# Upper parts split on GpSimd, tiles in batch order, and one more head of the last tile on ScalarE

## The chip, the cores and the metric

One Trainium2 chip, all 8 cores. Each core runs the same program on its own two batches of the 16; nothing is exchanged between cores. The metric is the device time in microseconds of the slowest core. On each core TensorE (PE), VectorE (DVE), ScalarE (ACT), GpSimd (POOL) and SyncE (SP, which only issues transfers here) run their own instruction queues in order and meet through semaphores.

## The reference

For x of shape (16, 256, 128) and a context of (16, 64, 128):

```python
x = x + xattn(layernorm(x), ctx)      # 16 heads of 8, softmax over 64 context rows, biases
h = layernorm(x)                      # then an RMS norm with norm_w
q = (h @ wq).reshape(B, T, 8, 2, 128)
sim = einsum('bthpd,hkpd->pbthk', q, keys)          # 8 heads, 2 lists of 32
# top 16 of each list, the 16 best of all sums s1[i] + s2[j] -> expert 32*i + j
hidden = gelu(h . expert_down[idx]) * relu(score)
x = x + sum over heads and the 16 kept of hidden * expert_up[idx]
```

There are 1024 experts. A head contributes only through the 16 pairs with the best sums, and only where the sum is above zero.

## The kernel before, in words

A core has two batches of 256 rows; a batch is two tiles of 128 rows, so there are four tiles: 0 and 1 of the first batch, 2 and 3 of the second. Each batch of x is one transfer (`x_loaded[0]`, `x_loaded[1]`).

Attention of a tile t: `norm_in`, `scale_in` (DVE) with `inverse_root(0, t)` on POOL between them; `turn_y`, `project_q`, `score` (PE) with copies on ACT; `find_peak` and `shift_scores` (DVE) for two halves of the heads; `turn_scores` (PE), `exps` (ACT), `attend` (PE), `divide` (DVE), `turn_attn`, `add_x`, `project_out` (PE); then `norm_attended` and `scale_attended` (DVE) with `inverse_root(1, t)` on POOL between them.

Experts of a tile: `turn_norm` and `similarities` (PE) give all 8 x 2 x 32 similarities in one PSUM bank. ACT copies them out (`copy_sims`, L637). They are spread to all 1024 pair sums by a matmul with a 0/1 matrix in float32r; so that nothing is lost, a similarity is split into an upper part rounded to float32r and the rest. The upper part is written by `copy_high` (ACT, L659, from PSUM) for tiles that are not in `HIGH_ON_POOL`, and by `pool_high` (POOL, L742, from the copy in SBUF) for tiles in it; `split` (POOL, L748) subtracts it and leaves the rest. `turn_sims` (PE) and `copy_simsT` (ACT) bring both into the layout for the matmul `pair(t, h)` (two matmuls of 512 columns, L476), which puts the 1024 sums of a head into two PSUM banks.

The cut of a head is found aside: `sort` (DVE, 8 best of each list, four heads at a time), `pair_cands` (POOL, L757 to L781, candidate sums of four heads), `find_best` (DVE, L923 to L930). Then ACT writes a mask of what is below the cut (`find_below`, L674), PE adds the masked -2^70 onto the same banks (`lower`, L486), and the head's sums are added up with a ReLU: `add_kept` (DVE, L961) from PSUM onto `kept(t)`. For the heads in `ACT_HEADS[t]`, ACT writes the ReLU to SBUF instead (`keep`, L681): the first one to `kept(t)`, the n-th to a buffer of its own, and POOL adds these on with `add_more(t, n)` (L790). The places alternate (`kept_more`): numbers 1 and 3 share the buffer `scores`, so `place_free` makes the keep of number 3 wait for the first addition. The first `add_kept` of such a tile waits for all additions of POOL (`kept_summed`).

```python
def place_free(engine, t, n):
    if n > 2:
        engine.wait_ge(kept_summed[t], n - 2)
def kept_more(t, n):
    return scores[:, t].rearrange("p s e -> p (s e)") if n % 2 else kept_even[:, t, :]
```

When the head `DVE_LAST[t]` is added, `turn_kept` (PE, two halves) turns the weights, `gate` (DVE, L972) multiplies them with the gelu of `hidden` (PE, ACT `gelu` L668), `mix` (PE, L505, eight matmuls over two halves) applies `up`, and `finish` (DVE, L977) adds x; SP stores the tile.

The order of everything is written out by hand, one list of calls for each engine, and an engine never leaves its order. `PLACES` gives each product its PSUM bank; `claim` makes PE wait until the bank's last holder was read. Pairs live in four slots of two banks. `KEEP_WARM` puts matmuls on zeros (L306) into the claim of some products; there are 24 of them. In the lists of before the tiles come in the order 0, 2, 1, 3 through attention.

## Time and profile before

| what | value |
|---|---|
| time, median of 3 runs | 96.72 us (96.41 to 97.05) |
| the profiled execution's own time | 97.01 us |
| its span on the slowest core (core 1) | 95.2 us |
| spans of cores 0 to 7 | 94.8, 95.2, 95.1, 94.9, 94.7, 95.0, 94.5, 95.0 us |
| granted TensorE clock | 1.00 on seven cores, 0.999 on core 6 |
| busy on core 1: PE, DVE, ACT, POOL | 88.0, 78.1, 67.2, 44.7 us |

The span runs from the first to the last instruction of one core; what the own time has beyond it, 1.8 us, lies around the program. Busy times of different engines overlap. The timeline views number microseconds from the start of the span, and what follows in brackets is how long the engine stood still before and for whom.

### The profile page before, as it was taken

Reading aid. Unit: us, or ns where it says so; the run is one execution under the profiler, and the core shown is the slowest. Engines: PE = TensorE matmul, PEld = TensorE weight load, DVE = VectorE, ACT = ScalarE, POOL = GpSimd, SP = SyncE. Lnnn points to the kernel's source line nnn. Section 1 sums busy time; section 2 is a strip of 40 time slices with the busy share of each in tenths; the row PEclk is TensorE's granted clock in tenths of the full one; section 3 lists DMA queues with packets and bytes.
Section 4 is the critical chain, followed back from the end, with each engine's and each line's share of the span. In section 5 each row is a group of like instructions: output and inputs, shape, how many; then the busy total and the mean of one; then the engine's idle time right before and its main releaser. Section 6 shows DMA issues by size and latency. Waiting matters only on the chain.

```text
span 95.2 us, 1926 instructions; the slowest of 8 cores (94.5 to 95.2 us)
## 1 busy us (share of the span) xinstructions
PE 88.0 (92%) x572; PEld 59.9 (63%) x572; DVE 78.1 (82%) x300; ACT 67.2 (71%) x100; POOL 44.7 (47%) x116
## 2 busy tenths in 40 slices
PE   5959999999999999999999996989889899999990
PEld 2234587878999535469877865732434357769990
DVE  0069999959958999999899999699998786999941
ACT  5004422765799998889489999999999999872000
POOL 1026850101889020258988898899706309000000
PEclk9999999999999999999999999999999999999999
DMA  0978988100000000000000000000000000000010
...
DMA packets 2026, 4.06 MB, mean 43 GB/s; under 512 B 224, under 2 KB 1376, under 8 KB 1888
## 3 DMA queue, kind: packets, MB, share of 16 engines
...
## 4 chain that ended last, share of the span: by engine, by line
PE 51%; DVE 15%; POOL 11%; ACT 9%; issue 7%; DMA 4%; POOLq 0%; DVEq 0%; ACTq 0%
DVE probsT L961 9%; PE psum L505 8%; PE psum L486 8%; PE psum L476 8%; ACT below L674 6%; DMA x_in<-in_x 4%; PE psum L306 4%; PE psum L466 4%; PE psum L495 3%; PE psum L376 3%; PE psum L400 3%; POOL sims_hl L748 2%; PE psum L439 2%; POOL cands L777 2%; PE psum L386 2%
## 5 line engine op out<-in xcount | busy, mean ns | idle before, releaser
L674 ACT ACTIVATE below<-psum,best 128x1024 bf16<-128x1024 f32 x32 | 34.4, 1128 | 1.8 <-PE psum L476 1.6
L961 DVE SCALAR_TENSOR_TENSOR probsT<-psum,probsT 128x1024 f32<-128x1024 f32 x24 | 29.1, 1218 | 2.6 <-PE psum L486 1.6
L476 PE MATMUL psum<-spread,simsT 128*128 128x512 f32 x64 | 23.2, 453 | 1.2 <-DVE probsT L961 1.1
L486 PE MATMUL psum<-below,below_ident 128*128 128x512 bf16 x64 | 19.0, 383 | 0.6 <-ACT below L674 0.6
L476 PEld LDWEIGHTS psum<-spread,simsT 128*128 128x128 f32 x64 | 10.6, 189 | 7.1 <-DVE probsT L961 5.1
L731 POOL TENSOR_TENSOR rstd<-var_eps,neg_half 128x1 f32<-128x1 f32 x8 | 4.4, 552 | 10.0 <-DVE var_eps L818 9.5
L486 PEld LDWEIGHTS psum<-below,below_ident 128*128 128x128 bf16 x64 | 4.4, 99 | 7.1 <-ACT below L674 4.2
L306 PE MATMUL psum<-zeros 128*128 128x512 bf16 x24 | 8.7, 388 | 0.1
L505 PEld LDWEIGHTS psum<-up,geluT 128*128 128x128 f32 x64 | 7.9, 192 | 1.0 <-issue 0.5
L400 PEld LDWEIGHTS psum<-v_blocks,probsT 128*128 128x128 f32 x64 | 7.9, 191 | 0.9 <-issue 0.5
L466 PEld LDWEIGHTS psum<-xnT,downT 128*128 128x128 f32 x64 | 7.8, 192 | 0.5
L505 PE MATMUL psum<-up,geluT 128*128 128x128 f32 x64 | 8.1, 276 | 0.0
L748 POOL TENSOR_TENSOR sims_hl<-sims,sims_hl 128x512 fp32r<-128x512 f32 x4 | 5.1, 1272 | 6.3 <-ACT sims_hl L659 6.3
L466 PE MATMUL psum<-xnT,downT 128*128 128x128 f32 x64 | 8.0, 276 | 0.0
L400 PE MATMUL psum<-v_blocks,probsT 128*128 128x18 f32 x64 | 8.0, 258 | 0.0
L926 DVE MATCH_REPLACE8 cands_rest<-best,cands 128x87 f32<-128x87 f32 x32 | 7.1, 235 | 0.0
L904 DVE MAX8 sorted<-sims 128x8 f32<-128x32 f32 x64 | 6.7, 178 | 0.0
L790 POOL TENSOR_TENSOR probsT<-probsT,kept_even 128x1024 f32<-128x1024 f32 x2 | 4.8, 2378 | 3.9 <-ACT kept_even L681 3.8
L790 POOL TENSOR_TENSOR probsT<-probsT,scores 128x1024 f32<-128x1024 f32 x2 | 4.8, 2382 | 3.9 <-ACT scores L681 3.9
L877 DVE TENSOR_REDUCE peak<-psum 128x8 f32<-128x512 f32 x8 | 5.3, 684 | 1.2 <-PE psum L376 1.1
L607 ACT ACTIVATE probsT<-psum 128x512 f32<-128x512 f32 x8 | 4.7, 599 | 2.3 <-PE psum L386 2.3
L923 DVE MAX8 best<-cands 128x8 f32<-128x38 f32 x32 | 4.0, 186 | 2.3 <-POOL cands L781 2.3
...
## 6 DMA issues: line engine op xcount, KB each, us to landing
...
downT<-in_downT SPq DMA_DIRECT2D x1, 512.0 KB, 10.5
up<-in_up SPq DMA_DIRECT2D x1, 512.0 KB, 11.3
spread<-in_spread POOLq DMA_DIRECT2D x1, 512.0 KB, 5.6
...
```

What stands on the lines that cost most here:

```text
L306: pe.matmul(bank(b), zeros[:], zeros[:].unsqueeze(1).to_broadcast([P, BANK // P, P]), start=True, stop=True)
L400: mm = pe.matmul(ps[:, c * w:(c + 1) * w], probsT[:, t, s, n * P:(n + 1) * P], v_blocks[:, t // BATCH_TILES, c, :, :].rearrange("p a d -> ...
L466: mm = pe.matmul(ps[:, n * P:(n + 1) * P], downT[:, c * P:(c + 1) * P], xnT[:, t, :], start=True, stop=True)
L476: mm = pe.matmul(ps[:, s * BANK:(s + 1) * BANK], simsT[:, t, h, :], spread[:, s * BANK:(s + 1) * BANK], start=True, stop=h in DIRECT[t], s ...
L486: mm = pe.matmul(bank(b + s), below_ident[:], below[:, b // 2, s * BANK:(s + 1) * BANK], start=False, stop=True, skip_group_check=True)
L505: mm = pe.matmul(bank(PLACES["out", t])[:, 0:D], geluT[:, t, s, n * P:(n + 1) * P], up[:, HALF_CHUNKS * s + n, :], start=(s == 0 and n == ...
L674: nc.scalar.activation(below[:, p.bank // 2, :], p.ps[:], ACT.Relu, scale=-1.0, bias=best[:, t, h, TOP - 1:TOP]).then_inc(below_ready[p.ba ...
L748: nc.gpsimd.tensor_tensor(sims_hl[:, t, :, 1, :], sims[:, t].rearrange("p h s k -> p h (s k)"), sims_hl[:, t, :, 0, :].bitcast(F32), ALU.s ...
L790: nc.gpsimd.tensor_tensor(kept(t), kept(t), kept_more(t, n), ALU.add).then_inc(kept_summed[t], 1)
L904: k = step(nc.vector.max(sorted8[:, t, h, s, :], sims[:, t, h, s, :]))
L926: reached[t, h] = step(nc.vector.match_replace(cands_rest[:, h, :], best[:, t, h, 0:MAX8], cands[:, t, h, EDGE:CANDS], 0.0))
L961: ins = nc.vector.scalar_tensor_tensor(kept(t), p.ps[:], 0.0, kept(t), ALU.max, ALU.add)
```

## The change

- `HIGH_ON_POOL` is all four tiles: ACT makes no `copy_high`, POOL makes a `pool_high` of each tile ahead of its `split`, and `sort` no longer waits for the upper part.
- `ACT_HEADS[3]` is (0, 1, 2, 5): in the last tile ACT keeps four heads, POOL makes three additions, DVE four `add_kept` instead of five.
- All four lists of calls are new: the tiles come in the order 0, 1, 2, 3, whole batches after one another. `load_spread` stands behind `inverse_root(1, 0)` on POOL.
- `PLACES` has other banks throughout, and `KEEP_WARM` asks for 19 matmuls on zeros instead of 24, at other places. `DVE_LAST` follows the lists.

Of `PLACES` only one entry is shown, and of the lists the new ones (PE, ACT, POOL, DVE in this order) with the first line of the old.

```diff
@@ -47,17 +47,17 @@
 assert all(i < MAX8 and j < MAX8 for i in range(TOP) for j in range(TOP) if (i + 1) * (j + 1) <= MAX8)
 
 
-ACT_HEADS = ((0,), (0,), (0, 1, 5), (0, 1, 5))
+ACT_HEADS = ((0,), (0,), (0, 1, 5), (0, 1, 2, 5))
 
 DVE_HEADS = tuple(tuple(h for h in range(RH) if h not in a) for a in ACT_HEADS)
 
-DVE_LAST = (7, 2, 6, 6)
+DVE_LAST = (6, 7, 2, 3)
 
 OUT_ORDER = (0, 1, 2, 3)
 
 DIRECT = ((), (), (), ())
 
-HIGH_ON_POOL = ()
+HIGH_ON_POOL = (0, 1, 2, 3)
...
 KEEP_WARM = {
-    ('attnT', 1): 1, ('hidden', 2, 0): 1, ('k', 0): 1, ('k', 1): 1, ('kept', 1, 1): 1, ('norm', 1): 1,
-    ('norm', 3): 1, ('pairs', 0, 6): 1, ('pairs', 1, 2): 1, ('pairs', 1, 4): 2, ('pairs', 1, 6): 1,
-    ('pairs', 2, 2): 1, ('pairs', 2, 4): 1, ('pairs', 2, 5): 1, ('probs', 0, 0): 1, ('q', 0): 2, ('simsT', 1, 0): 1,
-    ('simsT', 1, 1): 1, ('simsT', 3, 0): 2, ('y', 2): 2,
+    ('folded',): 1, ('hidden', 0, 0): 1, ('hidden', 1, 0): 1, ('hidden', 3, 1): 1, ('k', 0): 2, ('kept', 2, 0): 1,
+    ('kept', 2, 1): 1, ('pairs', 1, 6): 4, ('pairs', 1, 7): 1, ('pairs', 3, 0): 2, ('scores', 0, 0): 3,
+    ('simsT', 0, 1): 1,
 }
 
 SLOTS = BANKS // 2
@@ -97,40 +96,40 @@
...
 PLACES.update({("v", *at): b for at, b in {
-    (0,): 1, (1,): 2}.items()})
+    (0,): 0, (1,): 3}.items()})
...
@@ -510,27 +509,27 @@
-warm_up(); project_k(0); project_k(1); turn_y(0); project_q(0); project_v(0); score(0); turn_y(2)
...
+warm_up(); project_k(0); project_k(1); turn_y(0); project_q(0); score(0); project_v(1); turn_y(1)
+project_v(0); project_q(1); turn_scores(0, 0); score(1); attend(0, 0); turn_scores(0, 1); fold_keys(0)
+fold_keys(1); attend(0, 1); turn_scores(1, 0); fold_keys(2); turn_y(2); turn_attn(0); fold_keys(3)
+add_x(0); project_out(0); project_q(2); turn_y(3); turn_folded(); score(2); turn_norm(0); project_q(3)
+turn_scores(1, 1); similarities(0); attend(1, 0); score(3); turn_scores(2, 0); attend(1, 1)
+turn_scores(2, 1); turn_sims(0, 0); turn_scores(3, 0); attend(2, 0); turn_scores(3, 1); attend(2, 1)
+turn_sims(0, 1); pair(0, 0); attend(3, 0); pair(0, 1); turn_attn(1); add_x(1); lower(0, 0); pair(0, 2)
+project_out(1); lower(0, 1); attend(3, 1); turn_attn(2); hidden(0, 1); pair(0, 4); turn_norm(1)
+lower(0, 2); add_x(2); project_out(2); similarities(1); lower(0, 4); pair(0, 7); hidden(1, 0); pair(0, 3)
+lower(0, 7); hidden(1, 1); turn_sims(1, 1); lower(0, 3); turn_norm(2); pair(0, 5); turn_sims(1, 0)
+turn_attn(3); similarities(2); hidden(2, 1); add_x(3); project_out(3); lower(0, 5); pair(0, 6)
+hidden(0, 0); pair(1, 0); lower(0, 6); hidden(2, 0); turn_sims(2, 1); lower(1, 0); turn_kept(0, 0)
+turn_sims(2, 0); turn_norm(3); turn_kept(0, 1); pair(1, 3); similarities(3); pair(2, 1); pair(1, 2)
+lower(1, 3); mix(0, 0); lower(1, 2); pair(2, 0); lower(2, 1); mix(0, 1); lower(2, 0); turn_sims(3, 0)
+turn_sims(3, 1); pair(1, 1); pair(2, 5); hidden(3, 1); pair(2, 7); lower(2, 5); lower(1, 1); pair(3, 2)
+pair(3, 1); lower(3, 2); lower(2, 7); pair(1, 4); lower(3, 1); pair(1, 6); lower(1, 4); pair(1, 5)
+pair(1, 7); lower(1, 6); pair(3, 0); lower(1, 5); pair(2, 6); lower(1, 7); lower(3, 0); pair(2, 4)
+lower(2, 6); turn_kept(1, 1); turn_kept(1, 0); pair(3, 5); lower(2, 4); pair(2, 3); mix(1, 0); lower(3, 5)
+pair(2, 2); mix(1, 1); lower(2, 3); pair(3, 6); lower(2, 2); pair(3, 4); pair(3, 7); lower(3, 6)
+pair(3, 3); lower(3, 4); lower(3, 7); turn_kept(2, 0); hidden(3, 0); lower(3, 3); turn_kept(2, 1)
+mix(2, 0); turn_kept(3, 0); turn_kept(3, 1); mix(2, 1); mix(3, 0); mix(3, 1)
@@ -681,20 +680,20 @@
-copy_y(0); set_up(); copy_q(0); copy_y(2); copy_q(2); exps(0, 0); copy_y(1); exps(0, 1); copy_q(1)
...
+copy_y(0); set_up(); copy_q(0); copy_y(1); copy_q(1); exps(0, 0); exps(0, 1); exps(1, 0); copy_attn(0)
+copy_y(2); copy_folded(); copy_q(2); copy_y(3); copy_sim_w(); copy_x1(0); copy_norm(0); copy_q(3)
+exps(1, 1); copy_sims(0); exps(2, 0); exps(2, 1); copy_simsT(0, 0); exps(3, 0); exps(3, 1); switch()
+copy_simsT(0, 1); find_below(0, 0); copy_attn(1); find_below(0, 1); keep(0, 0); find_below(0, 2)
+copy_attn(2); gelu(0, 1); copy_norm(1); find_below(0, 4); copy_x1(1); copy_sims(1); find_below(0, 7)
+copy_x1(2); find_below(0, 3); gelu(1, 0); copy_simsT(1, 1); copy_norm(2); gelu(1, 1); copy_simsT(1, 0)
+find_below(0, 5); copy_attn(3); copy_sims(2); gelu(2, 1); find_below(0, 6); gelu(0, 0); find_below(1, 0)
+gelu(2, 0); copy_simsT(2, 1); keep(1, 0); copy_norm(3); copy_simsT(2, 0); copy_x1(3); find_below(1, 3)
+copy_sims(3); find_below(1, 2); find_below(2, 1); find_below(2, 0); keep(2, 1); keep(2, 0)
+copy_simsT(3, 0); copy_simsT(3, 1); find_below(1, 1); gelu(3, 1); find_below(2, 5); find_below(2, 7)
+keep(2, 5); find_below(3, 2); find_below(3, 1); keep(3, 2); find_below(1, 4); keep(3, 1); find_below(1, 6)
+find_below(1, 5); find_below(1, 7); find_below(3, 0); find_below(2, 6); keep(3, 0); find_below(2, 4)
+find_below(3, 5); find_below(2, 3); keep(3, 5); find_below(2, 2); find_below(3, 6); find_below(3, 4)
+find_below(3, 7); find_below(3, 3); gelu(3, 0)
@@ -791,11 +790,12 @@
-inverse_root(0, 0); inverse_root(0, 2); set_up(); add_bias(1); inverse_root(0, 1); add_bias(0)
...
+inverse_root(0, 0); inverse_root(0, 1); add_bias(2); set_up(); inverse_root(0, 3); add_bias(0)
+inverse_root(0, 2); inverse_root(1, 0); load_spread(); pool_high(0); split(0); pair_cands(0, 0)
+add_bias(1); pair_cands(0, 1); add_bias(3); inverse_root(1, 1); inverse_root(1, 2); pool_high(1); split(1)
+pair_cands(1, 0); pair_cands(1, 1); pool_high(2); split(2); inverse_root(1, 3); pair_cands(2, 0)
+pair_cands(2, 1); pool_high(3); split(3); pair_cands(3, 0); pair_cands(3, 1); add_more(2, 1)
+add_more(2, 2); add_more(3, 1); add_more(3, 2); add_more(3, 3)
@@ -976,20 +976,20 @@
-norm_in(0); scale_in(0); norm_in(1); block_k(1); norm_in(2); block_k(0); norm_in(3); scale_in(2)
...
+norm_in(0); scale_in(0); block_k(0); block_k(1); norm_in(1); scale_in(1); find_peak(0, 0)
+shift_scores(0, 0); block_v(0); find_peak(0, 1); shift_scores(0, 1); norm_in(3); find_peak(1, 0)
+norm_in(2); shift_scores(1, 0); find_peak(1, 1); scale_in(2); divide(0); shift_scores(1, 1); block_v(1)
+scale_in(3); norm_attended(0); scale_attended(0); find_peak(2, 0); find_peak(2, 1); shift_scores(2, 0)
+shift_scores(2, 1); sort(0, 0); find_peak(3, 0); shift_scores(3, 0); find_peak(3, 1); shift_scores(3, 1)
+sort(0, 1); find_best(0, 0); divide(1); divide(2); find_best(0, 1); norm_attended(1); add_kept(0, 1)
+scale_attended(1); divide(3); add_kept(0, 2); norm_attended(2); add_kept(0, 4); scale_attended(2)
+sort(1, 0); add_kept(0, 7); sort(1, 1); add_kept(0, 3); find_best(1, 0); add_kept(0, 5); norm_attended(3)
+sort(2, 0); add_kept(0, 6); scale_attended(3); sort(2, 1); gate(0, 0); gate(0, 1); find_best(2, 0)
+add_kept(1, 3); sort(3, 0); sort(3, 1); finish(0); find_best(2, 1); find_best(3, 0); add_kept(1, 2)
+find_best(1, 1); add_kept(1, 1); find_best(3, 1); add_kept(2, 7); add_kept(1, 4); add_kept(1, 6)
+add_kept(1, 5); add_kept(1, 7); add_kept(2, 6); gate(1, 0); add_kept(2, 4); gate(1, 1); finish(1)
+add_kept(2, 3); add_kept(2, 2); add_kept(3, 6); add_kept(3, 4); add_kept(3, 7); gate(2, 0); add_kept(3, 3)
+gate(2, 1); gate(3, 0); gate(3, 1); finish(2); finish(3)
```

## Rows read from the trace of the kernel before

**Rows 1.** The page's head line and its first part, busy time by engine.

```profile
span 95.2 us, 1926 instructions; the slowest of 8 cores (94.5 to 95.2 us)
...
PE 88.0 (92%) x572; PEld 59.9 (63%) x572; DVE 78.1 (82%) x300; ACT 67.2 (71%) x100; POOL 44.7 (47%) x116
```

**Rows 2.** Busy time by stretch, core 1: stretch, its length, then each engine (instructions), clock.

```profile
28.00:48.00 20.00, 19.51 (x118) 13.33 (x116) 18.73 (x86) 17.35 (x30) 10.25 (x28) 1.00 0.01 2
...
56.00:76.00 20.00, 17.80 (x81) 8.83 (x79) 17.79 (x75) 19.82 (x22) 14.29 (x27) 1.00 0.01 1
76.00:93.00 17.00, 16.93 (x113) 12.81 (x111) 14.28 (x18) 9.17 (x10) 2.37 (x1) 1.00 0.03 9
```

**Rows 3.** Groups of instructions: names, shapes, count | busy us, mean ns | idle before.

```profile
L674 ACT ACTIVATE below<-psum,best 128x1024 bf16<-128x1024 f32 x32 | 34.4, 1128 | 1.8 <-PE psum L476 1.6 <-DVE best L930 0.2
L961 DVE SCALAR_TENSOR_TENSOR probsT<-psum,probsT 128x1024 f32<-128x1024 f32 x24 | 29.1, 1218 | 2.6 <-PE psum L486 1.6
...
L748 POOL TENSOR_TENSOR sims_hl<-sims,sims_hl 128x512 fp32r<-128x512 f32 x4 | 5.1, 1272 | 6.3 <-ACT sims_hl L659 6.3
L790 POOL TENSOR_TENSOR probsT<-probsT,scores 128x1024 f32<-128x1024 f32 x2 | 4.8, 2382 | 3.9 <-ACT scores L681 3.9
...
L659 ACT ACTIVATE sims_hl<-psum 128x512 fp32r<-128x512 f32 x4 | 2.4, 606 | 0.0
...
L715 POOL COPY v_blocks<-for_kv 128x16 f32<-128x16 f32 x2 | 0.3, 206 | 0.0
```

**Rows 4.** Timeline of DVE on core 1, the start: start us, us, instruction.

```profile
4.86 0.29 DVE L812 BATCH_NORM_STATS2 stats<-x_in 128x6 f32<-128x128 f32 x1 [4.86 <-DMA x_in<-in_x]
...
9.17 0.69 DVE L877 TENSOR_REDUCE peak<-psum 128x8 f32<-128x512 f32 x1
```

**Rows 5.** The same on core 7.

```profile
7.16 0.29 DVE L812 BATCH_NORM_STATS2 stats<-x_in 128x6 f32<-128x128 f32 x1 [1.04 <-DMA x_in<-in_x]
```

**Rows 6.** Timeline of DVE on core 1, 19 to 28 us.

```profile
19.65 0.40 DVE L823 TENSOR_SCALAR xn<-psum,mean_var,rstd 128x128 f32<-128x128 f32 x1
...
27.66 0.50 DVE L923 MAX8 best<-cands 128x8 f32<-128x38 f32 x4 [0.93 <-POOL cands L781]
```

**Rows 7.** The chain that ended last, 16 to 31 us: start us, us, what.

```profile
22.23 0.60 ACT sims L637
22.83 0.50 ACT sims_hl L659
...
23.46 1.02 POOL sims_hl L748
```

**Rows 8.** DMA issues: instruction, size, us to landing.

```profile
spread<-in_spread POOLq DMA_DIRECT2D x1, 512.0 KB, 5.6
```

**Rows 9.** Timeline of ACT on core 1, 47 us to its end.

```profile
47.63 1.11 ACT L674 ACTIVATE below<-psum,best 128x1024 bf16<-128x1024 f32 x1 [0.20 <-DVE best L930]
...
61.30 1.02 ACT L681 ACTIVATE kept_even<-psum 128x1024 f32<-128x1024 f32 x1
62.21 5.13 ACT L674 ACTIVATE below<-psum,best 128x1024 bf16<-128x1024 f32 x5
...
82.22 1.11 ACT L674 ACTIVATE below<-psum,best 128x1024 bf16<-128x1024 f32 x1 [0.34 <-PE psum L476]
...
85.09 1.12 ACT L674 ACTIVATE below<-psum,best 128x1024 bf16<-128x1024 f32 x1 [0.40 <-PE psum L476]
```

**Rows 10.** Timeline of POOL on core 1, its last instruction.

```profile
78.53 2.37 POOL L790 TENSOR_TENSOR probsT<-probsT,kept_even 128x1024 f32<-128x1024 f32 x1 [3.81 <-ACT kept_even L681]
```

**Rows 11.** The chain that ended last, from 76 us.

```profile
83.07 0.46 PE psum L476 x2
...
83.97 0.43 PE psum L486 x2
...
89.20 1.06 PE psum L495 x8
90.26 2.69 PE psum L505 x24
```

More of the change, by code:

```diff
@@ L518, in _ @@
-            turn_scores(3, 0); turn_scores(1, 1); attend(1, 0); turn_sims(0, 1); turn_sims(0, 0); turn_scores(3, 1)
-            attend(1, 1); hidden(0, 0); pair(0, 0); turn_attn(2); add_x(2); attend(3, 0); pair(0, 3); attend(3, 1)
-            lower(0, 0); project_out(2); pair(0, 6); lower(0, 3); pair(0, 4); turn_attn(1); lower(0, 6); pair(0, 2)
-            lower(0, 4); pair(0, 1); add_x(1); project_out(1); lower(0, 2); turn_norm(2); pair(0, 5); lower(0, 1)
-            similarities(2); turn_attn(3); lower(0, 5); turn_norm(1); pair(0, 7); add_x(3); similarities(1)
@@ L523, in _ @@
-            turn_sims(2, 1); turn_sims(2, 0); project_out(3); lower(0, 7); hidden(0, 1); hidden(1, 1); hidden(1, 0)
-            pair(2, 1); turn_kept(0, 1); turn_kept(0, 0); turn_sims(1, 0); turn_sims(1, 1); turn_norm(3); lower(2, 1)
-            mix(0, 0); pair(2, 0); similarities(3); mix(0, 1); lower(2, 0); pair(2, 5); hidden(3, 1); hidden(2, 1)
-            pair(1, 0); pair(1, 1); lower(2, 5); turn_sims(3, 1); lower(1, 0); hidden(2, 0); turn_sims(3, 0)
-            lower(1, 1); pair(1, 4); pair(1, 3); pair(1, 5); lower(1, 4); pair(3, 0); lower(1, 3); pair(2, 3)
@@ L533, in _ @@
-            turn_kept(3, 0); turn_kept(3, 1); mix(2, 1); mix(3, 0); mix(3, 1)
+            warm_up(); project_k(0); project_k(1); turn_y(0); project_q(0); score(0); project_v(1); turn_y(1)
+            project_v(0); project_q(1); turn_scores(0, 0); score(1); attend(0, 0); turn_scores(0, 1); fold_keys(0)
+            fold_keys(1); attend(0, 1); turn_scores(1, 0); fold_keys(2); turn_y(2); turn_attn(0); fold_keys(3)
+            add_x(0); project_out(0); project_q(2); turn_y(3); turn_folded(); score(2); turn_norm(0); project_q(3)
@@ L983, in _ @@
-            scale_attended(0); find_peak(3, 0); shift_scores(3, 0); find_peak(3, 1); sort(0, 0); shift_scores(3, 1)
-            divide(2); sort(0, 1); find_best(0, 0); divide(1); find_best(0, 1); norm_attended(2); divide(3)
-            add_kept(0, 3); scale_attended(2); add_kept(0, 6); add_kept(0, 4); norm_attended(1); add_kept(0, 2)
-            scale_attended(1); add_kept(0, 1); add_kept(0, 5); sort(2, 0); sort(2, 1); norm_attended(3)
-            add_kept(0, 7); find_best(2, 0); scale_attended(3); gate(0, 0); gate(0, 1); sort(1, 0); sort(1, 1)
@@ L988, in _ @@
-            find_best(2, 1); finish(0); find_best(1, 0); sort(3, 0); sort(3, 1); find_best(1, 1); find_best(3, 0)
-            add_kept(1, 1); add_kept(1, 4); add_kept(1, 3); add_kept(1, 5); find_best(3, 1); add_kept(2, 3)
-            add_kept(2, 2); add_kept(1, 7); add_kept(2, 4); add_kept(1, 6); add_kept(1, 2); add_kept(2, 7)
-            add_kept(2, 6); add_kept(3, 3); gate(1, 1); add_kept(3, 4); gate(1, 0); add_kept(3, 7); add_kept(3, 2)
-            gate(2, 0); add_kept(3, 6); finish(1); gate(2, 1); gate(3, 0); gate(3, 1); finish(2); finish(3)
+            norm_in(0); scale_in(0); block_k(0); block_k(1); norm_in(1); scale_in(1); find_peak(0, 0)
```

55 lines of the change are left out of this document (13 added, 42 removed), and 6 rows, old and new, of the table PLACES.

## The prediction

> **What bounds the kernel now.** I read the page's first part, then the busy time by stretch, then the timelines of the stretches, and the chain last. TensorE is busy 88.0 of 95.2 us and VectorE 78.1 [rows 1], but no engine is the bound throughout. By stretch [rows 2]: from 28 to 48 us TensorE (19.5 of 20) and VectorE (18.7) both run nearly without a gap; from 56 to 76 ScalarE is the bound (19.8 of 20) and TensorE stands still 2.2 us; from 76 to 93 TensorE leads (16.9 of 17), because the last transposes and mixes come there. The granted clock is 1.00 in all three, so no clock is to be won back. ScalarE's full stretch is made of masks of 1128 ns mean [rows 3], issued 1.03 us apart when nothing waits (five in 5.13 us, the next instruction at once behind) [rows 9]. At the end the last mask starts at 85.09, its `lower` and `add_kept` follow, the last transposes of kept weights start at 89.20, and three mixes end the work [rows 9, 11].
>
> So what is to be won is (a) the time at which ScalarE begins its full stretch, (b) its instructions there, (c) the tail behind its last mask. I take these in turn, by following each list of calls with the durations of the rows.
>
> **(a) The front.** On core 1 the kernel begins when the first x lands at 4.86, and the first `find_peak` runs at 9.17 [rows 4]. The new order asks nothing of batch 1 before that; three matmuls on zeros in front of the scores may cost 0.2. On core 7 it is batch 1 that is late: DVE stands 1.04 us for it [rows 5]. That core, and those like it, gain up to 1 us. But the metric is the slowest core, and core 1, which waits for its first batch, is that one; so I count nothing for the late second batch itself.
>
> Behind it, two `shift_scores` no longer stand between `norm_attended(0)` and `scale_attended(0)`, which ended at 20.05 [rows 6]; walking the new DVE list I get 19.1. TensorE has one `score` and one `attend` fewer ahead of `similarities(0)`, so `copy_sims(0)` starts at about 21.2 instead of 22.23 [rows 7].
>
> Then comes the moved upper part. Before, `copy_high` held the chain 0.50 us and `split` 1.02 [rows 7]. The trace has no such copy on GpSimd. From below: a 16-column COPY took 206 ns; from above: a two-input operation on the same 128x512 took 1272 [rows 3]. I take 0.75, the middle, since neither row is near (one input, but all columns). So each upper part becomes 0.25 us later (from -0.3 to +0.8), and ScalarE is spared 0.5 us for each (606 ns with 0.1 overlap). The first `find_best`, which waited for GpSimd at 27.66 [rows 6], then has its candidates at 26.8, but `sort(0, 1)` and the third tile's peaks hold DVE until 27.0: 0.65 us earlier. `load_spread`, now behind `inverse_root(1, 0)`, is issued near 18.8 and lands 5.6 us later [rows 8] at 24.4; the first `pair` isn't due before 28, so this is hidden by 3 us.
>
> From 28 us the new TensorE list has, up to `pair(1, 0)`: 9 pairs of 0.46 and 7 `lower` of 0.43 [rows 11] (7.2 with their gaps), five `hidden` of 0.89, two `attend` of 0.83, two `similarities` of 0.87, and 3.1 of transposes, projections and zeros: some 18.4 us in a stretch of 18.5. It is TensorE's stretch now, since all four gelu inputs and the second tile's similarities come between the heads of tile 0. I add 0.4 for waits, as before had 0.5 in 20 us [rows 2]. The mask of (1, 0) then runs from 47.2 and ends at 48.25.
>
> **(b) ScalarE from there.** Behind its ninth mask (47.63 to 48.64 with the overlap [rows 9]) the kernel before had 23 masks of 1.03, 7 keeps of 0.92 (61.30 to 62.21 [rows 9]), 10 operations of 512 columns at 0.50 and 0.4 of small ones: 35.6. It took until 86.2, so 2.0 of waits. The new list has 23 masks, 8 keeps and 8 of 512 columns: 35.5. The keep that was added eats what the copies give back in this stretch, so (b) itself is nothing; the start is 0.4 earlier. Of the old 2.0, the last three masks waited 0.97 in sum for `pair` (the first and the last of them [rows 9]), behind transposes and a mix. In the new list pairs (3,4), (3,7), (3,3) have only `lower` between them, so I drop 1.0. ScalarE ends at 86.2 - 0.4 - 1.0 = 84.8.
>
> **(c) The tail.** Before: from ScalarE's end to `finish(3)` at 93.3, 7.1 us. Let K be the end of `keep(3, 0)`. GpSimd's three additions of 2.38 [rows 3] follow one another from K, so DVE may add its first head of tile 3 at K + 7.3; the head is there at K + 6.6. Three `add_kept` at 1.27 apart (1218 ns [rows 3] and the wait for the last), `gate(2, 0)` and the fourth end at K + 12.95. Two transposes of 0.5, three mixes of 0.9 and the `finish` take 3.9 [rows 11]: K + 16.9. ScalarE's end is K + 9.2. So the tail is 7.7, 0.6 longer. The extra keep takes 1.2 us from DVE and gives half of it back as a wait for GpSimd, which before had only two additions there, the last from 78.53 [rows 10]. If GpSimd were slower here each 0.1 us of an addition would count three times.
>
> GpSimd is slow for this: an addition of 1024 columns is 2382 ns there and 1218 on DVE with its ReLU [rows 3]. The Trainium skill (GPSIMD Engine Reference, Engine selection) says the same, that two-input elementwise work is about twice as slow there, and adds that one-input work is roughly at line rate. By this the copy would come out nearer 0.5 than 0.75, an estimate from that page, and the sum would be 0.1 better; by the rule for two inputs alone it would be 1.27 and the first candidates half a microsecond later. This trace agrees with the factor (1.96) and shows nothing of the copy.
>
> **The sum.** Start of the full stretch -0.4, waits in the last masks -1.0, tail +0.6: -0.8 us. Against the profiled execution, 97.01, that is 96.2; the median of the runs shown is 0.3 lower, and from it I get 95.9.
>
> The bank places cost nothing by themselves; a claim that now finds its bank unread would, and I have no row for it (0 to 0.5 us, taken as in the 0.4). Five matmuls on zeros fewer are 0 to 1.1 us (0.22 each); most stood in gaps, so 0.
>
> **The rivals.**
>
> *All waits close up* (faster by 1.5 to 2.5). If the lists fit as the hand walk has them, ScalarE is full from 47 to its end: 46.8 + 1.0 + 35.5 = 83.3, and with 7.7 the end is 91.0, 2.2 us earlier: 94.5. For it: DVE's remaining work, without a gap, ends at the same time. Against: before, 1 us of waits lay inside ScalarE's stretch although it was 99% busy, and two engines that are both full make each other wait.
>
> *TensorE's stretch breaks up* (slower). Between 28 and 47 us each `lower` stands in TensorE's list behind a `hidden`, a `similarities` or a transpose that waits for another engine, and the mask, the four slots and DVE hang on it. TensorE has 18.4 us of work in 18.5. If it stands still as often as from 56 to 76 (2.2 in 20 us [rows 2]), the full stretch begins 2.0 later than in the walk instead of 0.4: -0.8 + 1.6 = +0.8. If the same holds behind a late GpSimd for tiles 2 and 3 (an upper part of 1.27 twice in one chain, +1.0), it is +1.8: 98.5. It decides at 1.2 us of standing in that stretch for no gain, and at 2.2 for 1% slower. For it: the order by batches takes away other tiles' work that could fill; against: 28 to 48 before, with the same kinds of work, stood only 0.5.
>
> *The third addition holds the end*. If `keep(3, 5)`, which must wait for the first addition, or the additions themselves are 1 us later than K allows, DVE's four heads slide with them one to one: 96.9, no change. For it: they are in a strict row of 7.3 us; against: GpSimd was idle 3.8 us before such an addition [rows 10].
>
> *Nothing moves*: the waits in the last masks go, but DVE, which has its 1.27 us steps there, was the next limit: 96.5.
>
> **How the numbers follow.** My forecast case (95.9, own range 95.2 to 96.5) 0.42; waits close up 0.2; stretch breaks up 0.18; third addition and nothing moves together 0.2. A measurement of this kernel can tell about 1% from no change, 1 us. Faster by over 1% (below 95.75): the second case, and 0.21 of the first case's lower part: 0.41. Slower by over 1% (above 97.7): most of the broken stretch and a little of the third addition: 0.17. Within: 0.42. Range: from 94.4 (waits closed up) to 97.9, which leaves out about a tenth on each side.
>
> **What would show it.** Right: ScalarE without L659; a GpSimd copy near 0.75 us; first `find_best` at 27.0; mask (1, 0) near 47.2; no waits for `pair` in the last three masks; DVE's first tile-3 addition starting at the end of GpSimd's third, some 7.3 us behind `keep(3, 0)`; 7.7 us from ScalarE's end to the last `finish`. Wrong: TensorE standing over 1.2 us between 28 and 47; ScalarE below 95% busy between 48 and 70, waiting for cuts, which would mean GpSimd's chain of `pair_cands` is late; core 7 as the slowest instead of the one with the latest first batch.

## The result and the profile after

In the comparison with the kernel before on the same chip the ratio is 0.9944, 95% interval 0.9917 to 0.997: about 0.54 us faster, 96.1 where 95.9 was forecast. The profiled execution took 95.74 us (97.01 before). The ratio is taken over the fast executions alone, those near the fastest of their kernel (7 of the 19 of the changed kernel), and over all 19 of each the medians are 97.37 and 96.67, so the changed kernel's typical execution was 0.7 us slower there, not faster. Whole executions of the changed kernel scatter more: in 17 of 31 some core's span is over 1 us above the kernel's median span, before in 12 of 74 (see the experiment on the zeros in front).

So most readings below are taken inside one core: from the start of its first `find_peak` to the start of its last `finish`. Call it the body. On the eight cores of the profiled execution before it is 83.80 to 83.89 us, on those after 82.97 to 83.03. On the cores read here it is 83.81 before (core 1, 9.17 [rows 4] to 92.98) and 83.00 after (core 3, 8.65 to 91.65): -0.81 us.

The page's head line and busy time by engine, after:

```profile
span 94.0 us, 1911 instructions; the slowest of 8 cores (93.2 to 94.0 us)
...
PE 87.1 (93%) x567; PEld 60.0 (64%) x567; DVE 77.4 (82%) x299; ACT 66.3 (71%) x97; POOL 49.5 (53%) x121
```

Against [rows 1] GpSimd has 4.8 us more, ScalarE and VectorE 0.9 and 0.7 less. Busy time by stretch on core 3 (stretch, length, each engine, clock):

```profile
28.00:48.00 20.00, 19.84 (x133) 15.45 (x132) 18.69 (x88) 17.90 (x30) 13.47 (x39) 1.00 0.01 2
...
56.00:76.00 20.00, 18.21 (x88) 9.68 (x87) 18.34 (x77) 19.62 (x23) 11.67 (x23) 1.00 0.01 4
76.00:92.00 16.00, 15.22 (x100) 11.34 (x99) 12.39 (x15) 8.47 (x9) 5.42 (x3) 1.00 0.03 9
```

Against [rows 2]: TensorE stands 0.16 us from 28 to 48 instead of 0.5, so that stretch did not break up. From 56 to 76 ScalarE is again the engine that is full.

The front. GpSimd from 20 us, then the first `find_best` on DVE (the copy is L741, `split` L747; line numbers behind the lists are one lower than before on ScalarE, TensorE and GpSimd):

```profile
21.70 0.60 POOL L741 CAST sims_hl<-sims 128x512 fp32r<-128x512 f32 x1 [2.48 <-ACT sims L636]
22.46 1.26 POOL L747 TENSOR_TENSOR sims_hl<-sims,sims_hl 128x512 fp32r<-128x512 f32 x1 [0.15 <-POOL sims_hl L741]
```

```profile
26.66 0.50 DVE L923 MAX8 best<-cands 128x8 f32<-128x38 f32 x4
```

The copy is a CAST of 0.60 us, and 0.76 from its start to that of `split`. The first `find_best` now follows `sort(0, 1)` without a wait (0.93 for GpSimd before [rows 6]); from the first peak it is 18.01 us instead of 18.49.

ScalarE, from its last `keep`s to its end (mask L673, keep L680):

```profile
73.06 1.13 ACT L680 ACTIVATE probsT<-psum 128x1024 f32<-128x1024 f32 x1
73.97 1.23 ACT L673 ACTIVATE below<-psum,best 128x1024 bf16<-128x1024 f32 x1
75.58 2.12 ACT L673 ACTIVATE below<-psum,best 128x1024 bf16<-128x1024 f32 x2 [0.38 <-PE psum L475]
77.81 1.02 ACT L680 ACTIVATE scores<-psum 128x1024 f32<-128x1024 f32 x1
78.73 1.11 ACT L673 ACTIVATE below<-psum,best 128x1024 bf16<-128x1024 f32 x1
80.07 4.14 ACT L673 ACTIVATE below<-psum,best 128x1024 bf16<-128x1024 f32 x4 [0.22 <-PE psum L475]
```

The last four masks run as one row of 4.14 us. Before, the last three alone had waited 0.97 [rows 9]. GpSimd's additions and DVE's tail:

```profile
74.27 2.39 POOL L789 TENSOR_TENSOR probsT<-probsT,scores 128x1024 f32<-128x1024 f32 x1 [7.84 <-ACT probsT L680]
76.73 2.37 POOL L789 TENSOR_TENSOR probsT<-probsT,kept_even 128x1024 f32<-128x1024 f32 x1
79.18 2.39 POOL L789 TENSOR_TENSOR probsT<-probsT,scores 128x1024 f32<-128x1024 f32 x1
```

```profile
79.17 0.29 DVE L977 TENSOR_TENSOR y_out<-psum,x 128x128 f32<-128x128 f32 x1 [1.32 <-PE psum L504]
79.60 6.39 DVE L961 SCALAR_TENSOR_TENSOR probsT<-psum,probsT 128x1024 f32<-128x1024 f32 x5
...
91.65 0.29 DVE L977 TENSOR_TENSOR y_out<-psum,x 128x128 f32<-128x128 f32 x1 [1.50 <-PE psum L504]
```

Here the prediction's picture of the tail does not fit. The third addition ends at 81.57. DVE stands 1.32 us, but for `mix(1, 1)` ahead of `finish(1)`, and then has two heads of tile 2 to add; it comes to the first head that needs the third sum at about 82.2, 0.6 later than the sum is there. What stands between is in the chain that ended last (start, us, what):

```profile
78.24 0.89 PE psum L504 x8
79.13 0.45 PE psum L485 x2
...
79.60 1.24 DVE probsT L961
...
80.93 1.24 DVE probsT L961
...
82.21 0.74 PE psum L475 x2
82.95 0.46 PE psum L485 x2
...
83.44 1.24 DVE probsT L961
```

Mix, `lower`, DVE's addition, the `pair` in the banks that it freed, `lower`, addition: no GpSimd in it.

### The profile page after: what moved, and what is told of

Its sections match the earlier page's. It is cut to its first block, busy times and chain, and to the rows that moved or that the text cites. A ratio compares the mean times of both kernels' runs of the same rounds, so it can differ in the third digit from the quotient of the medians.

```text
span 94.0 us, 1911 instructions; the slowest of 8 cores (93.2 to 94.0 us)
## 1 busy us (share of the span) xinstructions
PE 87.1 (93%) x567; PEld 60.0 (64%) x567; DVE 77.4 (82%) x299; ACT 66.3 (71%) x97; POOL 49.5 (53%) x121
## 4 chain that ended last, share of the span: by engine, by line
PE 73%; ACT 13%; DVE 6%; issue 4%; POOL 1%; DVEq 0%; ACTq 0%; POOLq 0%
PE psum L475 12%; PE psum L485 12%; PE psum L504 7%; ACT below L673 6%; PE psum L465 6%; PE psum L399 6%; PE psum L385 4%; PE psum L305 4%; DVE probsT L961 4%; PE psum L322 4%; PE psum L438 4%; PE psum L494 3%; PE psum L375 2%; ACT simsT L662 2%; PE psum L456 2%
## 5 line engine op out<-in xcount | busy, mean ns | idle before, releaser
L673 ACT ACTIVATE below<-psum,best 128x1024 bf16<-128x1024 f32 x32 | 34.8, 1136 | 2.2 <-PE psum L475 2.0
L961 DVE SCALAR_TENSOR_TENSOR probsT<-psum,probsT 128x1024 f32<-128x1024 f32 x23 | 28.0, 1219 | 2.5 <-PE psum L485 1.6
L475 PE MATMUL psum<-spread,simsT 128*128 128x512 f32 x64 | 24.1, 464 | 1.3 <-ACT geluT L667 0.7
L789 POOL TENSOR_TENSOR probsT<-probsT,scores 128x1024 f32<-128x1024 f32 x3 | 7.2, 2388 | 7.9 <-ACT probsT L680 7.8
L465 PEld LDWEIGHTS psum<-xnT,downT 128*128 128x128 f32 x64 | 8.3, 193 | 0.8 <-issue 0.5
L727 POOL TENSOR_SCALAR var_eps<-mean_var 128x1 f32<-128x1 f32 x6 | 1.1, 191 | 11.2 <-DVE mean_var L814 11.1
L305 PE MATMUL psum<-zeros 128*128 128x512 bf16 x19 | 6.6, 409 | 0.0
L667 ACT ACTIVATE geluT<-psum 128x512 f32<-128x512 f32 x8 | 4.8, 599 | 1.9 <-PE psum L465 1.9
L930 DVE MAX8 best<-cands_rest 128x8 f32<-128x87 f32 x32 | 5.5, 235 | 0.0
L883 DVE TENSOR_TENSOR scores<-psum,peak 128x512 f32<-128x512 f32 x8 | 5.4, 683 | 0.1
```

Source lines behind the costliest of these rows:

```text
L305: pe.matmul(bank(b), zeros[:], zeros[:].unsqueeze(1).to_broadcast([P, BANK // P, P]), start=True, stop=True)
L465: mm = pe.matmul(ps[:, n * P:(n + 1) * P], downT[:, c * P:(c + 1) * P], xnT[:, t, :], start=True, stop=True)
L475: mm = pe.matmul(ps[:, s * BANK:(s + 1) * BANK], simsT[:, t, h, :], spread[:, s * BANK:(s + 1) * BANK], start=True, stop=h in DIRECT[t], s ...
L673: nc.scalar.activation(below[:, p.bank // 2, :], p.ps[:], ACT.Relu, scale=-1.0, bias=best[:, t, h, TOP - 1:TOP]).then_inc(below_ready[p.ba ...
L789: nc.gpsimd.tensor_tensor(kept(t), kept(t), kept_more(t, n), ALU.add).then_inc(kept_summed[t], 1)
L930: nc.vector.max(best[:, t, h, MAX8:TOP], cands_rest[:, h, :]).then_inc(cut_ready[q][t], 1)
```

## The experiments

Theories C, D and E are told apart here. C: step (c) as predicted, the tail hangs on GpSimd's third addition. D: it hangs on DVE's row of additions behind `finish(1)`, and one head fewer in it is what the edit gives. E: the matmuls on zeros moved from `q(0)` to the scores make some cores begin late. Beside them, which part of the change gives how much: the upper parts on GpSimd, the added keep, or the new order (theories A and B in the expectations). Each ratio is to the kernel before on the same chip; "body" is always the stretch defined above.

### The change again

> The changed kernel itself, as the anchor of this set. Both theories: 0.994 of the kernel before (0.5 us less). The first peak to the last instruction should be some 85.3 us on the slowest core, against 86.1 before.

Ratio 0.9935 [0.9909, 0.9962], body 83.0: the result holds in a second comparison. With late cores left out, the spans of single cores say the same as the body: before, 583 spans (9 over 96.0 left out) have a mean of 94.51; in this run 91 spans (5 over 94.9 left out) have 93.67, a difference of -0.84. With every span kept it is -0.71.

### The upper parts back on ScalarE, in the new order

```diff
-HIGH_ON_POOL = (0, 1, 2, 3)
+HIGH_ON_POOL = ()
 # ACT
-copy_sims(0); exps(2, 0)
+copy_sims(0); copy_high(0); exps(2, 0)
 # POOL
-pool_high(0); split(0)
+split(0)
```

(the same for tiles 1 to 3)

> The changed kernel with the upper parts back on ScalarE (copy_high behind copy_sims), its lists otherwise kept. Theory A (ScalarE is the bound from 47 us on, as predicted): four copies at 0.5 us, one before its full stretch, two in a stretch with waits of 0.2 to 0.6 us around them and one inside it: 0.5 to 1.0 us slower than the changed kernel, and L674's last mask ends 0.5 to 1.0 later. Rival B (the copies fall into ScalarE's waits for TensorE): no change within 0.2 us, since GpSimd's chain is shorter by 0.76 us a tile at the same time.

Ratio 0.9988 [0.9953, 1.0024]; body 83.20 (8.17 to 91.37 on core 0), first peak to first `find_best` 18.11. So in the new lists the move is worth 0.2 us of body (83.16 to 83.23 on the eight cores; by the two ratios 0.5, with intervals that overlap), which is what rival B expected. ScalarE was spared four copies of 0.61 [rows 3], 2.4 us, and GpSimd's chain got 0.76 longer for each; a tenth of the 2.4 reached the end.

### The upper parts on GpSimd, in the old order

```diff
-HIGH_ON_POOL = ()
+HIGH_ON_POOL = (0, 1, 2, 3)
 # ACT
-copy_sims(2); copy_high(2); copy_attn(3)
+copy_sims(2); copy_attn(3)
 # POOL
-split(2); pair_cands(2, 0)
+pool_high(2); split(2); pair_cands(2, 0)
```

(the same for the other tiles; nothing else differs from the kernel before)

> The kernel before with the upper parts of all tiles on GpSimd, its lists otherwise kept. The two copies measured so far: GpSimd's takes 0.60 us and holds the chain 0.76, ScalarE's 0.50. Theory A (ScalarE is full from 47 us on): the copies of tiles 1 and 3 stop taking 0.5 us there, 0.3 to 1.0 us faster from the first peak to the end. Theory B (they lay in its waits, as putting them back into the changed kernel cost only 0.2 us): within 0.3 us. If GpSimd's chain, which is full from 48 to 64 us in the kernel before, is the limit: 0.3 to 1.5 us slower.

Ratio 1.0169 [1.0122, 1.0215], body 85.50 (8.62 to 94.12 on core 0): 1.7 us longer. Timelines of GpSimd and DVE in this run:

```profile
46.28 0.61 POOL L742 CAST sims_hl<-sims 128x512 fp32r<-128x512 f32 x1
47.04 1.27 POOL L748 TENSOR_TENSOR sims_hl<-sims,sims_hl 128x512 fp32r<-128x512 f32 x1
...
57.70 1.26 POOL L748 TENSOR_TENSOR sims_hl<-sims,sims_hl 128x512 fp32r<-128x512 f32 x1
```

```profile
61.90 0.50 DVE L923 MAX8 best<-cands 128x8 f32<-128x38 f32 x4 [1.62 <-POOL cands L781]
```

GpSimd in the kernel before, for the same places:

```profile
43.02 0.20 POOL L757 TENSOR_SCALAR margin<-top_sim 128x4 f32<-128x4 f32 x1 [1.06 <-DVE top_sim L915]
...
56.61 1.27 POOL L748 TENSOR_TENSOR sims_hl<-sims,sims_hl 128x512 fp32r<-128x512 f32 x1
```

In the old order GpSimd has no gap from 43 us to beyond 60, so each copy pushes all behind it by 0.76. The last `split` starts 49.08 us behind the first peak (57.70 - 8.62); in the kernel before it was 47.44 (56.61 - 9.17). Two copies in the row are 1.52, measured 1.64, and DVE then waits 1.62 for candidates (0.73 at this place in the kernel before). In the new order the same row begins earlier. GpSimd in the changed kernel, the first and the last tile of it:

```profile
39.48 0.20 POOL L756 TENSOR_SCALAR margin<-top_sim 128x4 f32<-128x4 f32 x1
...
54.58 1.28 POOL L747 TENSOR_TENSOR sims_hl<-sims,sims_hl 128x512 fp32r<-128x512 f32 x1
```

The row begins 30.8 us behind the first peak (39.48 - 8.65) where before it was 33.9 (43.02 - 9.17), and the last `split` stands at 45.93 instead of 47.44, in spite of two copies more. The new order makes room for the copies; without it they cost 1.7 us.

### Three heads on ScalarE in the last tile, head 2 added late

```diff
-ACT_HEADS = ((0,), (0,), (0, 1, 5), (0, 1, 2, 5))
+ACT_HEADS = ((0,), (0,), (0, 1, 5), (0, 1, 5))
 # DVE
-add_kept(3, 6); add_kept(3, 4)
+add_kept(3, 6); add_kept(3, 2); add_kept(3, 4)
```

(pair, mask and `lower` of (3, 2) go behind those of (3, 6), `add_more(3, 3)` is gone)

> The changed kernel with three heads of the last tile on ScalarE as before; head (3, 2) goes to DVE and its pair, mask and lower stand behind those of (3, 6); GpSimd makes two additions in tile 3. Theory C (part c of the prediction: DVE's first head of tile 3 waits for GpSimd's third addition): that wait is gone and ScalarE has 0.9 us less, so the end comes 0.5 to 1.1 us earlier than in the changed kernel. Rival D (DVE and TensorE hold the tail, not the third addition, which the trace of the changed kernel shows ended 0.6 us before DVE came for it): one more add_kept of 1.27 us in DVE's last row of additions, 0.5 to 1.3 us later.

Ratio 1.0313 [1.0257, 1.0368], body 85.8 or more. And with the upper parts on ScalarE besides:

> Both parts undone in the changed kernel: upper parts on ScalarE and three heads kept in the last tile, so only the new lists, places and matmuls on zeros are left against the kernel before. Theory A with D: the new order alone is 0.5 to 1.5 us slower than the kernel before, and the two parts are what brings the gain. Rival (the order brings it all, through the earlier front and the last masks without waits): 0.3 to 0.8 us faster than the kernel before.

Ratio 1.0319 [1.0277, 1.036], body 85.8 too. Both miss all that was expected of them, and they do not answer the question. `pair(3, 7)` had to use banks of slot 0, where head (3, 2) lay, so TensorE and ScalarE stood nearly 2 us for the addition of (3, 2), and DVE's row of additions 1.73 us. That much is a cost of my places and not of the head. With other places:

```diff
-(3, 6): 4, (3, 7): 0}.items()})
+(3, 6): 4, (3, 7): 4}.items()})
```

(and the turned weights `kept(2, 0)` in bank 1)

> Three heads on ScalarE in the last tile again, with better places: pair (3, 7) takes the slot of (3, 6) and the turned weights of (2, 0) go to bank 1, so that TensorE no longer waits 1.8 us for the addition of head (3, 2). Theory C: 0.5 to 1.1 us faster than the changed kernel. Theory D: DVE has six additions in its last row instead of five, 0.5 to 1.5 us slower than the changed kernel. If the earlier version's loss of 3.5 us was the row of additions and not my places, it stays over 2 us.

Ratio 1.0199 [1.0167, 1.0231], body 85.74: still 2.7 over the change, more than C or D expected. ScalarE in this run, then DVE in its row of additions:

```profile
64.26 1.11 ACT L673 ACTIVATE below<-psum,best 128x1024 bf16<-128x1024 f32 x1 [0.83 <-PE psum L475]
65.81 1.11 ACT L673 ACTIVATE below<-psum,best 128x1024 bf16<-128x1024 f32 x1 [0.43 <-PE psum L475]
...
73.02 1.01 ACT L680 ACTIVATE probsT<-psum 128x1024 f32<-128x1024 f32 x1
```

```profile
85.01 2.55 DVE L961 SCALAR_TENSOR_TENSOR probsT<-psum,probsT 128x1024 f32<-128x1024 f32 x2 [0.40 <-PE psum L485]
...
89.25 1.23 DVE L961 SCALAR_TENSOR_TENSOR probsT<-psum,probsT 128x1024 f32<-128x1024 f32 x1 [1.08 <-PE psum L485]
```

Head (3, 2) had filled a hole: without its mask and keep at 63 to 66 us ScalarE waits 1.26 there, and `keep(3, 0)` starts at 73.02 instead of 73.06. The work that left the middle (1.03 + 0.92) gains nothing there. At the end it costs one addition, 1.27, and the places cost again: DVE waits 0.40 inside the row and 1.08 in front of the last addition. The 1.08 is a new conflict: `hidden(3, 0)` lies in bank 5, which `pair(3, 7)` now has too, so it waits 1.09 us for that head's addition and holds up the `lower` behind it. The three add up to the 2.7 measured. By the expectation a loss of over 2 us would have meant the row of additions and not the places; the waits show that it is half the one and half the other. So taking head 2 away moves a mask and the banks as well. A cleaner cut leaves all masks where they are and takes only the last keep.

### The last keep gone: heads 0, 1, 2

```diff
-ACT_HEADS = ((0,), (0,), (0, 1, 5), (0, 1, 2, 5))
+ACT_HEADS = ((0,), (0,), (0, 1, 5), (0, 1, 2))
 # DVE
-add_kept(2, 3); add_kept(2, 2); add_kept(3, 6)
+add_kept(3, 5); add_kept(2, 3); add_kept(2, 2); add_kept(3, 6)
```

(`keep(3, 5)` and `add_more(3, 3)` are gone)

> The changed kernel with three heads on ScalarE in the last tile, 0, 1 and 2; head 5 goes to DVE at the place where its keep was, nothing else moves. Theory D (DVE's row of additions holds the tail): one addition of 1.27 us more in that row, 0.9 to 1.4 us slower, although ScalarE has 0.9 us less. Rival (ScalarE's masks hold the tail): 0.5 to 0.9 faster.

Ratio 1.0049 [1.0003, 1.0094]; body 84.12 (8.80 to 92.92 on core 3), 1.12 more than the change. DVE's timeline, then ScalarE's:

```profile
79.53 7.73 DVE L961 SCALAR_TENSOR_TENSOR probsT<-psum,probsT 128x1024 f32<-128x1024 f32 x6
```

```profile
81.56 4.13 ACT L673 ACTIVATE below<-psum,best 128x1024 bf16<-128x1024 f32 x4 [2.02 <-PE psum L475]
```

Six additions in a row instead of five, from the same place (79.5), and the masks wait 2.02 us for the `pair`s, which wait for the banks that DVE's additions free. So the fourth kept head is worth 1.1 us: the largest single part of the change found here, and D's forecast.

Added to the 0.2 us of the upper parts, this says what the rest of the change is worth. The changed kernel without both parts would have a body of 83.00 + 0.20 + 1.12 = 84.3, by an estimate that takes the two as independent, 0.5 more than the 83.81 of before. The new lists, places and zeros alone would then lose time, and the kept head brings the gain. The kernel that was to measure this has the bank conflict in it (body 85.8), so it stays an estimate.

### No third addition

```diff
-add_more(3, 1); add_more(3, 2); add_more(3, 3)
+add_more(3, 1); add_more(3, 2)
...
-dve.wait_ge(kept_summed[t], len(ACT_HEADS[t]) - 1)
+dve.wait_ge(kept_summed[t], 2)
```

This kernel leaves head 5 of the last tile out of the sum.

> The changed kernel without GpSimd's third addition in tile 3 and without DVE's wait for it (head (3, 5) is kept by ScalarE but missing in the output). Theory C (the third addition holds the tail, part c of the prediction): 0.5 us faster than the changed kernel or more. Theory D (DVE's row of additions and the slots hold the tail; the third addition ended 0.6 us before it was wanted): the same time, within 0.2 us.

Ratio 0.9909 [0.9881, 0.9937]; body 82.99 (8.65 to 91.64 on core 1), against 83.00: nothing. GpSimd ends at 79.08 instead of 81.57, and DVE's tail does not move:

```profile
79.59 6.39 DVE L961 SCALAR_TENSOR_TENSOR probsT<-psum,probsT 128x1024 f32<-128x1024 f32 x5
...
91.64 0.29 DVE L977 TENSOR_TENSOR y_out<-psum,x 128x128 f32<-128x128 f32 x1 [1.50 <-PE psum L504]
```

Theory C falls: all eight cores of this run have a body of 82.96 to 83.16. (The ratio lies 0.0026 below the change's on the other chip and 0.0035 below that of the result; the intervals overlap, and the body gives no reason for a difference.)

### Zeros out of the second half

```diff
-('pairs', 1, 6): 4, ('pairs', 1, 7): 1, ('pairs', 3, 0): 2, ('scores', 0, 0): 3,
+('pairs', 3, 0): 0, ('scores', 0, 0): 3,
```

> The changed kernel without the seven matmuls on zeros before pairs (1, 6), (1, 7) and (3, 0), of which the chain of the changed kernel holds all (1.0, 0.2 and 0.4 us). If TensorE is the limit there: 0.5 to 1.5 us faster, the clock staying at 1.00. Rival (ScalarE's masks set the pace, the zeros only fill its waits): the same within 0.2 us. If the granted clock falls in that stretch: slower by 0.5 or more.

Ratio 0.9966 [0.9925, 1.0007], body 82.98 (8.10 to 91.08 on core 0). The chain after has the zeros ahead of `pair(1, 6)` in it:

```profile
66.42 1.00 PE psum L305 x4
```

Taking them out gained nothing, so the `pair` behind them would have waited anyway, and the clock stayed at 1.00 there. Being named in the chain is not being its cause.

### The zeros in front as before

```diff
-('scores', 0, 0): 3,
+('q', 0): 2, ('scores', 0, 0): 1,
```

> The changed kernel with two of the three matmuls on zeros that stand in front of the first scores moved to the claim of q(0), where the kernel before had two. Theory E: in the profiled runs of the last set a core whose TensorE had stood for 0.9 and 0.5 us around q(0) ran the zeros and scores that follow at half the granted clock, and had its first peak 1.5 us later than the others. With work in that gap no core should have its first peak behind 9.3 us or run over 94.5 us, and the median should lie at 96.0 or below. Rival: the late first peak comes from the transfers; then the same late cores appear.

Ratio 0.9942 [0.9917, 0.9967], body 82.98, median 96.07 over all its executions; the first peaks come at 7.93 to 8.67 us on the eight cores, and one of ten executions has a core over 94.5 us. An execution without a late core takes the same time as in the changed kernel; what changes is how often a core starts late. What a late core looks like shows in a profile of the changed kernel's front (the run without the keep, whose front is the same). TensorE on core 7 of it, then busy time in stretches of 2 us of that core:

```profile
6.41 0.30 PE L359 MATMUL psum<-for_q,y 128*128 128x128 f32 x1 [0.89 <-DVE y L823]
7.16 0.77 PE L364 MATMUL psum<-yT,for_q 128*128 128x128 f32 x2 [0.46 <-ACT yT L596]
7.72 1.49 PE L305 MATMUL psum<-zeros 128*128 128x512 bf16 x3
```

```profile
6.00:8.00 2.00, 1.14 (x4) 0.82 (x5) 1.43 (x5) 0.79 (x5) 0.36 (x2) 0.78 0.83 220
8.00:10.00 2.00, 2.00 (x11) 0.67 (x9) 0.47 (x1) 0.34 (x1) 1.44 (x5) 0.50 0.93 306
```

TensorE stood 0.89 and 0.46 us, then the granted clock reads 0.50 (1.2 GHz), three matmuls on zeros take 1.49 instead of 0.81, and the first peak comes at 10.43, 1.6 us behind that of core 3 (8.80). With two zeros at `q(0)` the 0.46 is filled (core 0 of this run: zeros from 5.84 for 0.60, `project_q` at 6.28 without a wait). Counting core spans over 1 us above their kernel's median, in all executions: in the nine runs with three zeros at the scores, two of them of the changed kernel, 85 of 736; in the three with two at `q(0)`, this one and the two below, 2 of 272; before, 13 of 592. Within one chip it is the same: 26 of 200 against 1 of 80 on the one of this run, 42 of 384 against 1 of 192 on the one of the kernels below. So the place of the zeros is shown to be the cause of most late cores. That each of the 85 had the lower clock is not shown, as only one execution of a run was profiled, and not all of it is settled: four of the changed kernel's spans, and some in other kernels with its front, are 8 us longer or nearly so; none of these was profiled, and their cause stays open.

### Mix and finish of tile 1 later

```diff
 # PE (zeros in front as in the run above)
-pair(2, 2); mix(1, 1); lower(2, 3); pair(3, 6); lower(2, 2)
+pair(2, 2); lower(2, 3); pair(3, 6); mix(1, 1); lower(2, 2)
 # DVE
-gate(1, 1); finish(1); add_kept(2, 3); add_kept(2, 2)
+gate(1, 1); add_kept(2, 3); finish(1); add_kept(2, 2)
```

> The front with the zeros moved, and mix(1, 1) on TensorE behind lower(2, 3) and pair (3, 6), finish(1) on DVE behind the addition of (2, 3). Theory D: DVE, which stood 1.3 us for mix(1, 1) with its row of five additions behind it, starts the row 0.6 to 0.9 earlier, and then GpSimd's third addition, which ends 7.4 us behind keep (3, 0), is what it waits for: 0.4 to 0.7 us faster than the changed kernel, 82.3 to 82.6 us from the first peak to the last finish instead of 83.0. Rival (TensorE or ScalarE holds the tail): 83.0.

Ratio 1.0018 [0.9992, 1.0044], body 83.49 (8.22 to 91.71 on core 5): 0.5 longer where D promised a gain. DVE, then ScalarE:

```profile
78.31 1.22 DVE L961 SCALAR_TENSOR_TENSOR probsT<-psum,probsT 128x1024 f32<-128x1024 f32 x1 [0.88 <-PE psum L485]
80.13 0.29 DVE L977 TENSOR_TENSOR y_out<-psum,x 128x128 f32<-128x128 f32 x1 [0.60 <-PE psum L504]
```

```profile
81.26 3.12 ACT L673 ACTIVATE below<-psum,best 128x1024 bf16<-128x1024 f32 x3 [0.84 <-PE psum L475]
```

The row did begin 0.9 us earlier against the first peak (70.09, was 70.95), but `finish(1)` in its middle waits 0.60, and the output's bank lies in the slot of `pair(3, 4)`: that `pair`, and ScalarE's mask with it, wait 0.84 for `finish(1)`. So D is right in what one addition more or less costs, and its forecast for this kernel missed, even in its sign, because it is too simple in what starts the row: the tail is a ring of DVE's additions, banks, `pair`s and masks.

### And `load_spread` ahead of `inverse_root(1, 0)`

```diff
-inverse_root(0, 2); inverse_root(1, 0); load_spread();
+inverse_root(0, 2); load_spread(); inverse_root(1, 0);
```

> The same with load_spread in front of inverse_root(1, 0), as it stood in the kernel before. If the transfer is hidden as predicted: the same as the kernel with the mix later, within 0.2 us. If it costs wqT bandwidth, the first similarities come later: up to 0.5 us slower.

Ratio 0.9989 [0.996, 1.0017], body 83.53, the same as without it. The 512 KB transfer is hidden in both places.

## Why the prediction was right, and where it was not

**The sum.** -0.8 predicted against the profiled execution; -0.81 in the body, -0.84 in the mean span of single cores with late ones left out. The comparison of whole executions gives -0.54, whose interval reaches -0.8 (0.9917). Cores which begin late (E) do not explain the rest, for with the zeros back in front the ratio is 0.9942, the same; the rest stays open. Term by term, from the first peak: the ninth mask ends 0.46 earlier (-0.4 was said), from there to ScalarE's end it is 1.02 shorter (-1.0), and the tail is 0.67 longer (+0.6). Each size is right, and two of the three came about otherwise than was said.

**(a) The front, late batch.** Nothing was counted for it, and nothing is seen of it in the body. The walk gave `scale_attended(0)` 0.95 us and `copy_sims(0)` 1.0 us earlier. From the first peak they came 0.58 (10.30, was 10.88) and 0.68 earlier (12.38, was 13.06). The upper part was taken at 0.75, which is what stands between the starts of the copy and of `split` (0.76, the copy itself 0.60). The Trainium skill (Perfetto Trace Analysis, GPSIMD Engine Instruction) advises to time this engine by the spacing of starts rather than by reported durations; here the spacing is 0.16 longer than the duration, and it was the spacing that decided (0.76 for each copy in GpSimd's full row). First `find_best`: -0.65 predicted, -0.48 measured, and at the place named, behind `sort(0, 1)`. TensorE's stretch: 0.4 of waits added, 0.16 found in 20 us; the ninth mask starts 0.56 earlier (37.90 behind the first peak, was 38.46), predicted 0.4. The sizes erred against one another. The prediction's second estimate for the copy, nearer 0.5, was closer to its duration of 0.60, but the chain paid the 0.76.

**The value of the moved upper part** came out smaller than the walk suggests, which spoke of 0.5 spared on ScalarE each time. In the new order the whole move is worth 0.2 us, in the old it costs 1.7. The prediction bounded its harm by "an upper part of 1.27 twice in one chain, +1.0", as a rival. The mechanism was right for the old order, and it was the order that kept it away.

**(b) ScalarE: the right end for the wrong reason.** Predicted: 1.0 of the waits in the last masks gone, the work the same (35.6 and 35.5), end 1.4 earlier. The end is at 75.56 behind the first peak instead of 77.04, 1.48 earlier. But ScalarE's waits did not shrink. Busy time from the end of the ninth mask to ScalarE's end, before on core 1 and after on core 3 (the fourth figure behind the length is ScalarE):

```profile
48.64:77.40 28.76, 26.56 (x137) 15.62 (x135) 26.21 (x133) 28.21 (x36) 21.10 (x52) 1.00 0.01 3
77.40:86.21 8.81, 8.81 (x53) 5.98 (x52) 7.78 (x9) 7.83 (x9) 2.37 (x1) 1.00 0.00 0
```

```profile
47.66:76.00 28.34, 26.55 (x138) 15.46 (x137) 26.61 (x125) 27.20 (x34) 19.29 (x46) 1.00 0.01 4
76.00:84.21 8.21, 8.06 (x44) 5.07 (x44) 6.51 (x7) 7.87 (x8) 5.42 (x3) 1.00 0.03 9
```

In the last 8 to 9 us ScalarE stands 0.34 instead of 0.98, as was said. In the stretch ahead of it it stands 1.14 instead of 0.55, so that in sum it is 1.48 after 1.53. What became less is its busy time, 35.07 instead of 36.04. The walk had counted eight operations of 512 columns in the new list up to the last mask, where it is seven, since `gelu(3, 0)` stands behind that mask, against ten before. In the walk's prices that makes 0.6 less work instead of 0.1, and 0.4 less waiting instead of 1.0. That the two errors cancelled is luck.

The added keep was counted as work that the copies pay back, and in (c) as 1.2 us taken from DVE of which half comes back. By the experiment with heads 0, 1, 2 it is worth 1.1 us: it takes an addition out of the row on DVE, with which the last four masks would wait 2.02.

**(c) The tail: the step that failed.** "Three additions follow one another from K, so DVE may add its first head of tile 3 at K + 7.3" is true (K = 74.19, sum at 81.57 = K + 7.38), but not what holds DVE. It reached that head at K + 8.0, since it stood 1.32 for `mix(1, 1)` and had two heads of tile 2 ahead. Without the third addition the body is 82.99, unchanged. That "the extra keep" gives half of its 1.2 us back "as a wait for GpSimd" is false: there is no such wait. The number, 7.7 us from ScalarE's end to the last `finish`, was measured as 7.73 (84.21 to 91.94), and that is luck in part: K came 0.9 earlier against the first peak than the walk had it (65.54, walk 66.4), and all behind K was 0.8 longer (ScalarE's end K + 10.0 instead of K + 9.2, last `finish` K + 17.75 instead of K + 16.9). Both ends slipped alike, and the difference stayed.

**The rivals.** "All waits close up" failed by 1.4 us: ScalarE kept 1.48 of waits and the tail was no shorter. "TensorE's stretch breaks up" was the wrong side: 0.16 us of standing, where it needed 1.2. "The third addition holds the end" did not come: the third sum is there 0.6 us before DVE wants it, and without it nothing changes. "Nothing moves" had the number too small (96.5, measured 96.1) but named what holds the tail: DVE and its steps of 1.27 us. The total came out within 1%, as the forecast case had it; the 0.41 for more than 1% did not come. What the sum left out altogether is E: 13 of the 19 executions whose median is 97.37 have a late core. It did weigh three matmuls on zeros in front of the scores, as 0.2 us of work, and not what their leaving `q(0)` does to the clock.
